# The gate's five products over 96 equal columns in place of one

**Trace summary.** One profiled execution on the slowest core, in us unless ns is written; L12 is line 12 of the kernel. 1 busy time (PEld: TensorE's weight loads), 2 busy tenths in 40 slices (PEclk: granted clock), 3 DMA queues, 4 the chain that ended last, 5 costly groups with the idle time before them and its releaser, 6 DMA issues. The chain is left out here.

```text
span 6697.9 us, 130352 instructions
## 1 busy us (share of the span) xinstructions
PE 6343.4 (95%) x47744; PEld 4370.9 (65%) x47744; DVE 4377.2 (65%) x14119; ACT 3619.7 (54%) x8525; POOL 2393.7 (36%) x2576
## 2 busy tenths in 40 slices
PE   4899999998999999999999989999999899999986
PEld 3666766666666666666666666667666566666664
DVE  1566666666666666667666666666666666666664
ACT  2455555555555555455555555555555555555553
POOL 3333333333333333333433433433333333333320
PEclk9999999999999999999999999999999999999996
DMA  4233333232332332332332333332332323323310
GB/s 99 51 74 67 63 76 71 58 76 58 68 78 59 68 77 60 65 78 57 71 77 58 70 66 62 77 70 59 76 72 57 75 59 68 78 60 69 77 43 6
DMA packets 775623, 443.87 MB, mean 66 GB/s; under 512 B 383985, under 2 KB 762115, under 8 KB 774946
## 3 DMA queue, kind: packets, MB, share of 16 engines
q1 hardware_dynamic: 774946, 435.15, 30.9%
HBM read 23.76 MB, written 19.27 MB: 6 GB/s over the span
## 5 line engine op out<-in xcount | busy, mean ns | idle before, releaser
L1485 POOL TENSOR_TENSOR wmat<-c_diag,kerg 128x320 f32<-128x320 f32 x2304 | 2044.1, 928 | 2689.0 <-issue 1230.2
L491 PE MATMUL PA<-hR,wmat 128*64 128x196 f32 x23040 | 2207.0, 336 | 119.7 <-PEq L1516 59.2
L491 PEld LDWEIGHTS PA<-hR,wmat 128*64 128x64 f32 x23040 | 1541.0, 136 | 742.6 <-issue 469.9
L553 PE MATMUL PB<-accC,wps 128*96 128x448 f32 (+3 forms) x1280 | 507.4, 540 | 2.0 <-DVE wps L1162 2.0
L520 PE MATMUL PA<-xcur,c_exp_w 96*128 96x392 f32 x1024 | 490.0, 608 | 2.9 <-ACT h1p L880 1.3
L870 ACT ACTIVATE accR<-PA 128x392 f32<-128x392 f32 x576 | 286.2, 497 | 349.3 <-PE PA L491 339.1
L880 ACT ACTIVATE h1p<-PA,bn 128x392 f32<-128x392 f32 x512 | 339.2, 678 | 219.6 <-PE PA L520 209.7
L553 PEld LDWEIGHTS PB<-accC,wps 128*96 128x96 f32 (+1 forms) x1280 | 212.1, 179 | 319.1 <-issue 238.5
L936 ACT ACTIVATE room<-PD 128x784 f16<-128x784 f32 x320 | 262.8, 821 | 256.5 <-PE PD L458 256.3
L1504 POOL TENSOR_TENSOR v<-enh,x 96x784 f32<-96x784 f32 x64 | 119.9, 1874 | 786.3 <-DVE enh L1379 786.3
L1341 DVE TENSOR_TENSOR big<-PC,c_mask 112x308 f32<-112x308 f32 (+2 forms) x448 | 200.4, 447 | 304.0 <-PE PC L698 304.0
(11 more groups left out here) (229 smaller groups left out, 11326.7 us busy)
## 6 DMA issues: line engine op xcount, KB each, us to landing
hR<-h1p SPq DMA_DIRECT2D x1024, 106.0 KB, 2.3
hR<-h1p SPq DMA_DIRECT2D x512, 212.0 KB, 4.9
accC<-accR SPq DMA_DIRECT2D x512, 196.0 KB, 3.5
hR<-h1x SPq DMA_DIRECT2D x512, 53.0 KB, 4.4
kerg<-kernp SPq DMA_DIRECT2D x512, 50.0 KB, 2.4
xcur<-in_x SPq DMA_DIRECT2D x64, 294.0 KB, 5.0
out_dram<-xw SPq DMA_DIRECT2D x64, 294.0 KB, 6.3
accC<-accR SPq DMA_DIRECT2D x128, 98.0 KB, 2.7
```

The costliest lines, as they stand in the source:

```text
L491: ins = pe.matmul(PA[64 * t:64 * t + 64, bank("C", q), p % 2 * CW:(p % 2 + 1) * CW], wmat[:, p % WSLOTS, t, dx].rearrange("p c r -> p (c r ...
L553: m = pe.matmul(PB[0:C, r, 0:ACOL[r]], wps[0:kept, n, :], data, start=(n == 0), stop=(n == NB - 1))
L1485: m = gp.tensor_tensor(wmat[:, p % WSLOTS, t], cst["diag"][:].unsqueeze(1).unsqueeze(3).to_broadcast([128, K5, GC, ROUT]), taps.unsqueeze( ...
```

**Starting point.**

| What | Value |
|---|---|
| median of 3 runs | 6705.51 us (6702.85 to 6712.52) |
| the profiled execution | 6699.69 us, span 6697.9 us |
| mean granted TensorE clock | 0.963 |
| PE (TensorE products) busy | 6343.4 us, 95% |
| PEld (TensorE weight loads) busy | 4370.9 us, 65% |
| DVE (VectorE) busy | 4377.2 us, 65% |
| ACT (ScalarE) busy | 3619.7 us, 54% |
| POOL (GpSimd) busy | 2393.7 us, 36% |
| gate products L542, PE | 640 instructions, median 245 ns |
| gate addition L1154, DVE | 64 instructions, median 164 ns |

**Reference program.**

```python
out = silu(_bn(out, bn2_g, bn2_b, bn2_m, bn2_v))   # [image, 576 channels, 28, 28]
s = out.mean(axis=(2, 3))
z = silu(s @ se_w1.T + se_b1)                      # 24 values for each image
sc = jax.nn.sigmoid(z @ se_w2.T + se_b2)           # 576 values for each image
out = out * sc[:, :, None, None]
wpw = jnp.einsum('be,eoc->boc', rw, pw_w)
out = jnp.einsum('boc,bchw->bohw', wpw, out)
```

**Change tried.** The five products with se_w2 read z as 96 equal columns (a stride of zero), where they read it as one column. Product n writes its 96 equal results to columns 96n to 96n+95 of the second bank of PB, where it wrote column n. VectorE's addition reads columns 0, 96, 192, 288 and 384. All waits and all orders stay.

```diff
                             elif b:
                                 pe.wait_ge(ready["se_z"], at["se_z"] + 1)
                                 for n in range(NB):
-                                    m = pe.matmul(PB[0:128, 1, n:n + 1], cst["se_w2"][:, n * 128:(n + 1) * 128], z[:], start=True, stop=True)
+                                    m = pe.matmul(PB[0:128, 1, n * C:(n + 1) * C], cst["se_w2"][:, n * 128:(n + 1) * 128],
+                                                  z[:, 0:1].to_broadcast([RED, C]), start=True, stop=True)
                                 m.then_inc(ready["se_logit"], 1)
...
                             dve.wait_ge(ready["se_logit"], at["se_logit"] + 1)
-                            dve.tensor_tensor(sg[:, 0, :], PB[:, 1, 0:NB], cst["se_b2"][:], ALU.add).then_inc(ready["se_biased"], 1)
+                            dve.tensor_tensor(sg[:, 0, :], PB[:, 1, 0:NB * C:C], cst["se_b2"][:], ALU.add).then_inc(ready["se_biased"], 1)
```

**After the run.** New time over old: 0.9914, so faster.

The changed kernel takes 6644.19 us (median of 5 runs, 6639.4 to 6665.32) against 6703.69 us before (5 runs): a ratio of 0.9914, interval 0.9898 to 0.9931, or 59.5 us less. The profiled executions have spans of 6642.4 and 6697.9 us, 55.5 us apart. The mean granted clock went from 0.963 to 0.979. Of the five runs, the one of 6665.32 us had a mean clock of 0.974, the others 0.978 to 0.980.

What follows compares the result with a forecast made beforehand. TensorE, busy for 95% of the span, was taken to bound the pass. Of 141 us lost to the clock over 64 gates, three quarters were counted: 6705.5 - 106 = about 6600 us, range 6555 to 6706 us.

Steps and rivals of the forecast that it cites:

- the mechanism: Around the gate, one-column products stream almost nothing and the clock soon falls to 0.50; wider products should count as work.
- the clock falls at every gate: Soon after the one-column products, the granted clock was said to fall to 0.50 at every gate looked at.
- The wait of 0.56 us for z: At the gate, between the expansion product and the second ten one-column instructions, TensorE was said to wait 0.56 us.
- How much clock there was to win: At the gates: 1.7 us at one, 2.9 us at another, mean taken as 2.2 us, 141 us over 64 gates.
- a quarter would not reach the end: Of 141 us, three quarters (106 us) counted; the clock may still fall at some gates, and later VectorE and ScalarE waits take some.
- this clock time would be time of the program: Behind the gate, all 141 us was taken as TensorE time of the expansion and projection, on the path.
- the added columns cost nearly nothing: In the ten instructions, 128-column weight loads set the pitch of about 120 ns, so streaming 96 columns fits under them.
- The rival: Clock falls as before, stream exceeds loads: 640 instructions cost 80 ns more, 51 us, ending at 6757 us; slower by over 0.2%: 0.06.

**Why the prediction was right, and where it was off.**

The prediction was 6600 us with a range of 6555 to 6706 us, and faster at 0.77. The direction and the mechanism held, the size was off: 59.5 us came where about 106 us were forecast.

**The main cause of the gain: the clock seldom falls behind the gate now.** Before, 57 of 64 gates were followed by a drop, a stretch of 3.4 or 6.8 us in which the granted clock was 0.50 (1.2 GHz); with the change 5 were. Around such a fall TensorE ran ten instructions of one column, an expansion product and ten more instructions of one column. The clock time lost near the gates fell from 127.0 to 18.6 us. With the results merely spaced 96 columns apart, and the products at one column, the time stayed (ratio 0.9993, 0.9984 to 1.0003), and 58 gates had a drop. With the five products ahead of the silu widened in place of those behind it, the clock stayed up as well (5 drops) and the kernel took 6652.82 us against 6701.71 us. The Trainium skill ("TensorE: Matmul & The Clock Gate", section "What's actually happening") says that activity of TensorE releases the throttle, and that its clock is 1.2 or 2.4 GHz. This case's traces agree: their record of the clock holds 0.50 and 1.00 alone, and it fell around one-column products that the profile books as busy.

**That the clock falls at every gate** was read from a few gates; 7 of 64 had no drop before. Whether a gate has one hangs also on where it falls in time. The stretches at 0.50 begin and end on one even grid in time. Among gates with 0.9 to 1.5 us from their first product on z to the next grid point, 17 of 18 had a drop before and 4 of 12 with the change; between 2.1 and 2.5 us it was 16 of 16 and 0 of 8. Between 1.5 and 2.1 us it was 17 of 17 before, and with the change no gate fell there. With the change and the tanh moved ahead of one eviction 17 gates did, and all 17 had a drop. So a part of the small count of 5 may be luck of place; how large a part is not shown.

**The wait of 0.56 us for z** was misread. It is idle time of the weight loads, while the expansion product ahead of them streamed on, to a modelled end at 3388.87 us (3387.94 + 0.93), past the start of the z products at 3388.79 us. In the whole program the products stood idle for z once, for 0.3 us, in both kernels. Two lines of the kernel before:

```profile
3387.94 0.93 PE L520 MATMUL PA<-xcur,c_exp_w 96*128 96x392 f32 x2
...
PE PB L542 <- ACT z L904: 0.3, 1, 0.3
```

**How much clock there was to win** was put at 2.2 us a gate, 141 us, from two windows. It was 127.0 us, 1.98 us a gate.

**That a quarter would not reach the end** was put at 35 us, for drops that stay and for waits later in the pass together. 18.6 us of clock time stayed with the drops, and the waits later in the pass took nothing: from the projection's end to the next gate both kernels need 87.39 us. The 108.4 us of clock time recovered are close to the forecast's 106 us of program time by chance, as that figure was meant to have the waits taken off.

**That this clock time would be time of the program was the step that failed.** The prediction took all of it for TensorE time on the path, and looked for waits only later in the pass, not right behind the gate. The 108 us of clock brought 55.5 us of span. A drop of 3.4 us takes 1.7 us of clock time but had made its pass only 0.69 us longer (99.55 against 98.86 us); a drop of 6.8 us takes 3.4 us and had made it 2.33 us longer. The first four microseconds behind the gate aren't bound by TensorE at full clock: the last expansion product waits for ScalarE to empty its bank (its weight load stood idle for 0.74 us until then, with the clock at 1.00 and with a drop), and the projection waits for the weights that VectorE scales behind ScalarE's tanh, ready 4.2 us after the gate at full clock and behind most drops of 3.4 us. Slow expansion products had filled these gaps. With the change the wait for these scaled weights (wps) is 17.1 us in all, where it was 2.0 us. Moving the tanh ahead of one eviction closed the wait at full clock, 98.31 against 98.87 us a pass. On the kernel before, the same move left the time where it was (1.0006, 0.9996 to 1.0015), since its passes with a drop had no such wait.

**That the added columns cost nearly nothing** held. The ten loads take 1.19 us in both kernels, and the product behind them starts 0.08 us later; a full-clock pass is 98.87 us against 98.86 us (two passes before). The rival, the clock falling as before and 80 ns more for each of 640 instructions (a figure that no row gave), did not happen. The ten instructions keep a pitch of some 120 ns with 96 columns as with one. That their loads of 128 weight columns set it is the likely reason: the products ahead of the silu, with 24 weight columns, did not get their 96 columns for nothing, 0.63 us more for ten. The Trainium skill ("TensorE: Matmul & The Clock Gate", section "LDWEIGHTS (loading the stationary operand)") says that a load's time goes with its columns and not with its rows. This case's trace agrees: the load of 24 x 128 weights has a median of 187 ns and that of 96 x 128 weights one of 190 ns, in the kernel before.

The Trainium skill ("TensorE: Matmul & The Clock Gate", section "Terms") puts the penalty at about the throttled time x (1 - K/N), where K of every N clock pulses pass. At a clock of 0.50 that is half of the time, which gives an estimate of 127 us near the gates before the change. The passes measured 67 us as what these drops cost the program (40 x 0.69 us and 17 x 2.33 us), and the measurement decides: here the formula gives clock time, of which the program lost about half.

**What to carry to other kernels.**

A stretch of products with one column counts as busy in a profile and can still lower TensorE's clock for the dense work behind it; look at the granted clock of the few microseconds after it, and where loads set the pitch anyway, let the products read their vector as many equal columns. Before counting the recovered clock as time, compare whole passes with and without a drop in the kernel as it is: here the trace before already held passes of 98.86, 99.55 and 101.19 us, which give 67 us as the cost of the drops, where the sum of the clock time says 127 us. Only two of the passes clear of the loop's ends were at full clock there, which is a thin base. And when the length of a pass changes, look at the clock again: its gates move to other places on the grid on which the clock changes. With passes shorter by 0.56 us, 23 gates had a drop in place of 5, and most of the gain was gone. A run without drops shows little until its gates have been at the places where others had them.

**What was not expected of the hardware.**

More drops came with less idle time: with the tanh ahead, TensorE waited less behind the gate than in the changed kernel, and 23 gates had a drop in place of 5. The stretches at 0.50 began and ended on one even grid in time, to within 0.01 us, in all seven traces, and all 17 drops of 3.4 us with the tanh ahead lay in one part of it. And the clock can stay at 0.50 for 6.8 us while TensorE runs dense products: 2 us inside such a drop of the kernel before showed TensorE busy for all of them.
